# Where distances, point transposes and search passes stand in a two-layer perceiver kernel, up to the second norm

## The diff under test

TensorE: `dist(2)` goes from after chunk 1 to after chunk 0, the points' transposes from after chunk 1 to after chunk 3, `dist(3)` from after chunk 3 to after chunk 4, and `dist(4)` from after chunk 6 to behind all chunks, ahead of the unread products and the bias products that follow. The unread products between chunks go from five times six to three times four. `dist(5)` to `dist(9)` move to other places in and behind the first attention. ScalarE: the copy of the second half of the queries goes ahead of the four copies of the values. VectorE: the passes that stand ahead of each piece of stage work are counted anew. The number of distances and passes is the same.

```diff
-                project(2, wk, "k_filled", "ld_wk", {2: 5})
-                project(0, lambda k: wq(k, 0), "q_filled", "ld_wq", {3: 6})
-                project(1, lambda k: wq(k, 1), "q_filled", "ld_wq", {4: 7})
+                project(2, wk, "k_filled", "ld_wk", {7: 5})
+                project(0, lambda k: wq(k, 0), "q_filled", "ld_wq")
+                project(1, lambda k: wq(k, 1), "q_filled", "ld_wq", {0: 6, 7: 7})
...
                 queries_transposed(1)
-                dist(8)
...
                 for g in range(5, 16):
+                    if g == 8:
+                        dist(8)
                     prep_after(g, 4 + g % 2, max(g - 1, 5))
...
                 if k == KT - 1:
                     m.then_inc(sem("xattn0_filled"), 1)
-                if i == 1:
+                if i == 0:
                     dist(2)
+                if i == 3:
                     pe.wait_ge(sem("totals_read"), 1)
                     transpose_points(1)
-                if i == 3:
+                if i == 4:
                     dist(3)
-                if i == 6:
-                    dist(4)
-                if 3 <= i < 8:
-                    hold_clock(6, 2, S)
+                if 4 <= i < 7:
+                    hold_clock(4, 2, S)
+            dist(4)
             hold_clock(9, 2, S)
...
             first_attention()
-            dist(9)
             transpose_x(2)
...
             m.then_inc(sem("route_filled"), 1)
+            dist(9)
...
                 evac_queries(0)
+                evac_queries(1)
                 act.wait_ge(sem("qkv_done"), 1)
                 for b in range(NB):
                     for dup in range(2):
                         cp(vsb[S * dup:S * dup + S, b, :], bank[7][S * b:S * b + S, 0:DKV]).then_inc(sem("v_ready"), 1)
-                evac_queries(1)
...
                 rope(bank[6][:, 0:DKV], D, 1)
-                search(24, 29)
+                search(21, 26)
                 for h in range(2):
                     dve.wait_ge(sem("q_filled"), h + 1)
                     rope(bank[4 + h], h * HALF, 4)
-                    search(*((29, 33), (33, 37))[h])
+                    search(*((26, 30), (30, 32))[h])
...
+                search(32, 34)
                 sdv = sden[:, :].rearrange("p (a r j) -> p r a j", a=2, r=4)
...
-                search(37, 38)
+                search(34, 36)
...
-            search(0, 2)
+            search(0, 6)
             sums()
-            search(2, 17)
+            search(6, 12)
             for b in range(NB):
+                if b:
+                    search(12, 14)
                 dve.wait_ge(sem("xattn0_filled"), b + 1)
...
-            search(17, 24)
+            search(14, 21)
             first_attention()
             aggregate(2, parts=4)
-            search(38, 43)
+            search(36, 43)
             index_parts(0)
```

## The computation

```python
def reference(x, ctx_4096, ...):
    # x: 2 x 64 x 1024, ctx: 2 x 1024 x 1024, float32
    x = x + _L0_xattn_ref(_layernorm(x, axis=-1), ctx_4096, ...)   # fake_quant both, then matmul
    x = x + _L0_attn_ref(_layernorm(x, axis=-1), wq, bq, wk, bk, wv, bv)  # rope, 32 heads, 8 kv heads, softmax
    x = x + _L0_ffn_ref(_layernorm(x, axis=-1), A, B, Wr)          # top 16 of 64 experts of rank 16
    x = x + _L1_xattn_ref(ctx_4096, _layernorm(x, axis=-1), w, b)
    x = x + _L1_attn_ref(_layernorm(x, axis=-1), Wq, Wk, Wv, Wo)
    x = x + _L1_ffn_ref(_layernorm(x, axis=-1), route_w, A, Bw)    # best of 8 experts
    ...

def _L1_xattn_ref(xyz, feat, affine_w, affine_b):
    xy = xyz[:, 0:2, :]
    inner = 2.0 * jnp.einsum('bcn,bcm->bnm', xy, xy)
    sq = jnp.sum(xy * xy, axis=1)
    pdist = sq[:, None, :] - inner + sq[:, :, None]
    idx = jax.lax.top_k(-pdist, K)[1]                              # 16 nearest of 1024, from ctx alone
    gathered = jnp.take_along_axis(feat, flat_idx[:, None, :], axis=2)
    ...
```

## Where the time went without the edit

| what | before |
|---|---|
| median of 3 runs | 259.96 us (257.42 to 261.27) |
| profiled execution, its own time | 255.97 us |
| its span | 254.2 us |
| PE busy | 212.3 us (84%) |
| DVE busy | 184.9 us (73%) |
| ACT busy | 79.2 us (31%) |
| POOL busy | 27.4 us (11%) |
| the chain that ended last, by engine | PE 50%, DVE 37%, ACT 6%, issue 4% |
| PE clock granted, 37 to 50 us | 0.87 |
| PE clock granted, 60 to 78 us | 1.00 |
| PE clock granted, 78 to 85 us | 0.68 |

### Profiler output for the unedited kernel

The page is one execution under the profiler, slowest core; times in us unless marked ns, Lnnn a source line. Parts: engine busy times, 40 slices in busy tenths (PEclk is TensorE's granted clock), DMA queues, the critical chain, the costliest instruction groups (busy, mean ns, idle before and its releaser), DMA issues.

```text
span 254.2 us, 4815 instructions
## 1 busy us (share of the span) xinstructions
PE 212.3 (84%) x2083; PEld 137.4 (54%) x2085; DVE 184.9 (73%) x319; ACT 79.2 (31%) x125; POOL 27.4 (11%) x38
## 2 busy tenths in 40 slices
PE   0448999998998888899868995879878999897983
PEld 0223446763477776544544455869766565644561
DVE  1987999969988589899999997974761118841432
ACT  2699535100022767800893031000101032320010
POOL 3196530300000003000000001000010000000000
PEclk9999998899998699999999997759999999999999
DMA  6999799980000058994099957610295000000002
GB/s 205 409 412 394 284 412 323 302 358 28 0 0 4 0 168 236 293 353 122 0 375 402 414 219 268 246 72 5 43 401 222 0 0 3 3 0 4 0 0 83
DMA packets 16866, 44.88 MB, mean 177 GB/s; under 512 B 1795, under 2 KB 7045, under 8 KB 15822
## 3 DMA queue, kind: packets, MB, share of 16 engines
q1 hardware_dynamic: 16550, 43.91, 48.0%
q10 hardware_dynamic: 296, 0.67, 0.8%
HBM read 43.99 MB, written 0.59 MB: 175 GB/s over the span
## 4 chain that ended last, share of the span: by engine, by line
PE 50%; DVE 37%; ACT 6%; issue 4%; DMA 2%; POOL 1%; POOLq 0%; SPq 0%; DVEq 0%
PE banks L684 8%; PE banks L367 7%; PE banks L472 6%; DVE knn_d L986 6%; PE banks L420 6%; DVE idx L981 5%; DVE idx L994 5%; DVE v L977 5%; DVE v L990 4%; PE banks L309 3%; PE banks L339 2%; ACT ard L750 2%; PE banks L303 2%; PE banks L322 2%; ACT xnT L846 2%
## 5 line engine op out<-in xcount | busy, mean ns | idle before, releaser
L1347 POOL TENSOR_SCALAR veps<-mv 128x1 f32<-128x1 f32 x6 | 1.6, 269 | 201.6 <-DVE mv L963 88.5
L472 PE MATMUL banks<-are,xnT 128*128 128x256 f32 (+1 forms) x64 | 21.9, 492 | 0.7 <-ACT xnT L846 0.7
L977 DVE MAX8 v<-banks 128x8 f32<-128x1024 f32 x16 | 19.5, 1218 | 2.2 <-PE banks L303 2.2
L990 DVE MAX8 v<-knn_d 128x8 f32<-128x1024 f32 x16 | 19.6, 1228 | 0.5
L981 DVE FIND_INDEX8 idx<-v,banks 128x8 uint32<-128x1024 f32 x16 | 19.6, 1224 | 0.0
L994 DVE FIND_INDEX8 idx<-v,knn_d 128x8 uint32<-128x1024 f32 x16 | 19.5, 1219 | 0.0
L986 DVE MATCH_REPLACE8 knn_d<-v,banks 128x1024 f32<-128x1024 f32 x16 | 19.4, 1215 | 0.0
L309 PE MATMUL banks<-cst 128*64 128x256 bf16 (+1 forms) x142 | 19.2, 290 | 0.0
L309 PEld LDWEIGHTS banks<-cst 128*64 128x64 bf16 (+1 forms) x142 | 15.1, 111 | 5.6 <-issue 4.2
L303 PE MATMUL banks<-knn_rows 24*128 24x512 bf16 x32 | 11.1, 430 | 8.4 <-DVE knn_d L986 6.8
L339 PE MATMUL banks<-cst,ring 128*128 128x128 f32 x96 | 14.9, 299 | 2.5 <-ACT arc L750 1.5
(11 more groups left out here) (198 smaller groups left out, 351.0 us busy)
## 6 DMA issues: line engine op xcount, KB each, us to landing
ring<-in_ctx SPq DMA_DIRECT2D x4, 1024.0 KB, 10.0
are<-in_L_attn_wq SPq DMA_DIRECT2D x1, 4096.0 KB, 25.5
ring<-in_L_ffn_A SPq DMA_DIRECT2D x4, 1024.0 KB, 15.3
are<-lo_scratch SPq DMA_DIRECT2D x4, 1024.0 KB, 8.4
ard<-in_L_attn_Wq SPq DMA_DIRECT2D x1, 4096.0 KB, 21.3
ring<-lo_scratch SPq DMA_DIRECT2D x4, 1024.0 KB, 4.9
arc<-in_L_attn_Wo SPq DMA_DIRECT2D x1, 4096.0 KB, 13.9
ard<-in_ctx SPq DMA_DIRECT2D x3, 1024.0 KB, 16.7
```

Source lines behind the costliest of these rows:

```text
L472: m = mm(qkv_out[g], xnTk[:, k, :], w(k), start=False, stop=(k == KT - 1))
L977: v.max(v8[:, 0, :], dist_of(t)[:, :]).then_inc(sem("max_done"), 1)
L990: v.max(v8[:, 1, :], knn_d[:, :]).then_inc(sem("max_done"), 1)
```

## Forecast, written ahead of the run

VectorE's search passes were taken to bound the kernel to about 152 us; 3.7 us plus up to 1 us lost, 2.4 and about 0.5 us given back, a loss of about 1.5 us: 261.3 us, between 257 and 265.

## On the chip

The edit cost 2.8% of the run time.

The kernel after takes 263.33 us (median of 10 runs, 261.65 to 265.06) against 256.66 us for the kernel before, run beside it (10 runs, 254.1 to 261.27). The ratio is 1.0285, with a 95% interval from 1.0237 to 1.0332: the change makes the kernel slower, by 6.7 us between the medians. This ratio goes by the fast runs of each kernel; beside the experiments, twelve of 13 runs of the kernel before took 255.3 to 260.6 us at a mean granted clock of 0.93 to 0.96, and one took 251.2 us at 0.97. The profiled execution took 262.96 us and has a span of 261.1 us, 6.9 us longer than before.

The account below looks back on a forecast made before the run.

Parts of the forecast that it names:

- TensorE stands still at dist(4): End of first stage: TensorE idle until about 41 us, as dist(4) waits for pass 14's take-out behind the norm's statistics.
- the term for the work behind dist(4): Unread and bias products on TensorE after dist(4): 9.7 us as before, so x transposes near 51.5 us instead of 49.3.
- The projection of the keys: Behind the x transposes: keys projected at about 56.5 us, with VectorE idle some 8 us until then.
- The loss: VectorE before the keys: 21 passes made where it had 24, so 3 passes, 3.7 us, plus up to 1 us lost.
- the gains: VectorE's shorter idles: 2.4 us given back at the exponentials and about 0.5 us at scores and queries.
- the exponentials: VectorE's 3.4 us wait for the exponentials: two passes laid there take back about 2.4 us.
- scores and queries: Queries' copy ahead of the values': scores start about 1.1 us sooner; about 0.5 us given back after TensorE's later start.
- The other way it named: dist(4) released early, 26 unread products at full clock, x transposes at about 46 us: time near 255 us.

## Review

### Why the prediction was right in its direction and short in its size

The prediction was 261.3 us, a loss of about 1.5 us by its sum, with a range of 257 to 265 us. Measured were 263.33 us against 256.66 us for the kernel before run beside it, a loss of 6.7 us, or 2.85% by the ratio, an outcome to which it gave a chance of 0.13. That the time lies in the range is in part luck: the prediction started from 259.96 us for the kernel before, 3.3 us more than was measured beside the kernel after, and this hid 3.3 us of a loss that it had some 5 us too small.

**The main cause of the loss is that TensorE stands still at dist(4), and this the prediction had right.** dist(4), the distances of the fifth tile of points, was put ahead of the unread products (made only to keep TensorE busy) and the bias products, and it needs VectorE's take-out in pass 14, which the new counts put behind the norm's statistics. TensorE took its products in program order, so 44 unread products and the bias products that need no distance stood behind it. The trace has a stop of 7.71 us there, ended by the take-out. Moving only dist(4) behind those products took the kernel from 263.33 to 249.62 us; putting only that placement and the three later passes into the kernel before took it from 257.01 to 268.53 us. Of the 13.1 us by which the transposes of x came later than with dist(4) moved, 7.6 us are the wait; the other 5.5 us are the work behind it at a low clock.

**The step that failed is the term for the work behind dist(4).** The prediction took 9.7 us for the unread and bias products, as in the kernel before, and so came to transposes of x at 51.5 us, keys at 56.5 us and an idle VectorE of 8 us. Measured: release at 41.99, transposes at 56.33, keys at 62.66 and 13.5 us of idle VectorE. From the end of dist(4)'s product pair, the same instructions took 13.4 us. TensorE's clock fell while it stood still and was granted at 0.50, the lower of its two levels (1.2 GHz), from 38 to 52 us: nine unread products took 2.13 us in place of 1.17, the bias products 3.78 in place of 1.98, 26 unread ones 5.52 in place of 4.69 (3.03 with dist(4) moved, all at the full clock). By the Trainium skill, *TensorE: Matmul & The Clock Gate*, section "Part 1: The HAM clock gate (the "warmup" mystery)", the clock has two levels and is set by how busy the engine has been recently; the two traces agree, with 0.50 behind the stop and 1.00 where 66 unread products filled it, but the kernel before had 0.50 from 44 to 46 us though TensorE was busy throughout.

With those 66 products ahead of dist(4) the transposes came at 50.83 us, 0.7 us from the predicted 51.5. That nearness is luck: dist(4) was released 1 us later than predicted, and at full clock the work behind it took 8.1 us and not 9.7, for the 9.7 of the kernel before had a stretch at the low clock in it. So the prediction was right about the wait, and its price for the work behind it was that of another clock.

The projection of the keys was also put too short: from the transposes to the rope (the position arithmetic on the projected keys) it took 6.3 us, where the prediction had 5.0.

**The loss was mis-sized; the gains came out in their sum and not in their parts.** At the rope of the keys the kernel after is 6.2 us late (62.66 against 56.42 us) with 21 passes made in place of 24, which is 3.6 us more: 9.9 us lost by then, where the prediction had up to 4.7. By the last search pass the lag is 7.1 us, so 2.8 us were given back in the attention and behind it; the prediction had 2.9 (2.4 at the exponentials, 0.5 at scores and queries). But VectorE's wait for the exponentials went from 3.4 us to none and one of 1.0 us for the routing went too, while its waits for the queries grew from 1.2 to 1.8 us and the one for the scores from 0.6 to 2.0. Scores and queries gave no gain on VectorE's side but a loss of 2.0 us.

**The other way it named was a real one.** It said that if dist(4) was released early and the 26 products ran at full clock, the norm's six microseconds would reach the attention and the time be near 255 us. With pass 14 made ahead of batch 1's sums, dist(4) was released at 36.50 us, but the 26 products took 5.54 us at the low clock, and the time was 256.28 us. With dist(4) moved behind the unread products the 26 took 3.03 us, the statistics stood at 40.0 us, and the time was 249.6 us, 7.4 us under the 257.01 us of the kernel before. How much of these 7.4 us the change's other parts bring is open, for one of the 13 runs of the kernel before took 251.2 us, at a mean granted clock of 0.97 where the others had 0.93 to 0.96.

What stays open is how much of the 6.7 us the clock is in the total. Up to the transposes it is 5.5 us. With 50 unread products ahead of dist(4), which left its release where it was, the transposes came 2.5 us earlier and the time was 259.95 us, 3.4 us less than that of the kernel after. With 66 the gain doesn't show in the time (263.5 us), since a stop of 3.4 us came later that the kernel after doesn't have at that place. The kernel with pass 14 ahead of the sums has its keys at 56.44 us, 0.7 us from those with 66 products (57.15), and takes 256.3 us; that the clock is worth some 5 us in the total is argued from this, not shown.

### What to carry to other kernels

A product that waits for another engine holds up all that stands behind it on TensorE, so put it behind the work that doesn't need it, and check the count that it waits for against where the other engine now reaches it: here moving one line was worth 13.7 us. When passes are moved on one engine, each wait of the others that counts those passes has to be placed anew. And price work behind a stop by rows at the low clock as well: the same 44 unread products and bias products took 13.4 us behind it and 8.1 us where there was none.

### What the runs showed of the hardware that was not expected

The clock also fell behind a stop much shorter than the 7.7 us one. With pass 14 made ahead of the sums, TensorE stood still for 1.65 us (34.85 to 36.50 us), and this is the stretch from 38 to 40 us (length, PE, PEld, DVE, ACT and POOL busy, clock granted, DMA share, GB/s):

```profile
38.00:40.00 2.00, 2.00 (x6) 1.06 (x5) 1.92 (x4) 0.19 (x1) 0.00 (x0) 0.50 1.02 398
```

It stayed at 0.50 until past 46 us. Nor does it take a stop. In the kernel before, TensorE was busy without a gap from 40 to 50 us, and yet the clock was at 0.50 from 44 to 46 us, behind bias products with one contraction row:

```profile
44.00:46.00 2.00, 2.00 (x11) 1.64 (x10) 1.83 (x9) 0.00 (x0) 0.59 (x2) 0.50 1.03 230
```

With dist(4) moved, the same sequence ran at 1.00 throughout, and the 26 unread products took 3.03 us where they took 4.69 before. Why the one falls and the other not wasn't tested. Each kernel has one trace, and its clock differs between executions: with dist(4) moved three runs had a mean of 0.97 and one, of 254.44 us, had 0.94.

The stop of 3.4 us belongs to a place in the program. With 69 unread products more it came after 125 of the 128 value products, with 66 after all 128: three more products ahead, three fewer behind. With 50, a stop of 0.69 us stands 15 products behind the value products, where 16 would be the same place:

```profile
98.01 0.33 PE L339 MATMUL banks<-cst,ring 128*128 128x128 f32 x1
99.03 0.98 PE L339 MATMUL banks<-cst,ring 128*128 128x128 f32 x7 [0.69 <-issue]
```

The two long stops begin under a load of the second expert weights (`ring<-in_L_ffn_B`), and one packet of the instruction queue (q8) ran in each between 93 and 94 us. By the Trainium skill, *Runtime: NRT & Kernel Launch*, section "Instruction fetch mechanics", the instructions are refilled in blocks by a DMA queue of the sequencer. A refill held up by that load is a guess that the traces don't bear out: with 66 products nearly all DMA work had ended by 94 us and TensorE stood still until 96.20, the stop of 0.69 us has no DMA work under it, and in the kernel after a q8 packet ran between 97 and 98 us, at the end of the same load, without a stop. The cause stays open.
